# Three scan layers: rows of C read per state, from four copies in DRAM

**Trace summary.** How to read it: one execution, slowest core, us unless ns; L and a number is a source line. 1 busy time by engine, 2 the same in 40 slices (tenths; PEclk the granted TensorE clock), 3 DMA queues, 4 the chain that set the end, 5 groups by cost and what they waited for, 6 DMA issues and landing times.

```text
span 742.8 us, 12020 instructions
## 1 busy us (share of the span) xinstructions
PE 677.3 (91%) x3898; PEld 345.4 (47%) x3898; DVE 529.3 (71%) x837; ACT 434.3 (58%) x795; POOL 442.0 (60%) x410
## 2 busy tenths in 40 slices
PE   8799999999999998775988889889999999999997
PEld 6345454444544444332656656644343434344342
DVE  2699899999989899686458888567672735546271
ACT  4687887778798775732566666456361625435260
POOL 1688777778777777673666666456162635536250
PEclk8899999999999999886899999799999999999999
DMA  6366455435444543225000000099275362718100
GB/s 203 103 168 157 123 145 148 124 74 136 128 119 111 124 125 88 67 59 115 1 2 3 3 4 8 2 194 217 48 164 112 90 134 55 160 33 177 27 1 22
DMA packets 30510, 70.08 MB, mean 94 GB/s; under 512 B 4756, under 2 KB 20584, under 8 KB 30056
## 3 DMA queue, kind: packets, MB, share of 16 engines
q1 hardware_dynamic: 29848, 68.58, 38.6%
q10 hardware_dynamic: 592, 0.63, 0.3%
HBM read 66.77 MB, written 2.43 MB: 93 GB/s over the span
## 4 chain that ended last, share of the span: by engine, by line
PE 44%; DVE 6%; ACT 3%; DMA 1%; issue 1%; POOL 0%; SPq 0%; DVEq 0%; POOLq 0%; ACTq 0%
PE pair L914 22%; PE pair L1000 11%; PE pair L828 3%; ACT big L1311 2%; PE pair L877 2%; PE pair L843 2%; PE pair L891 1%; DMA big<-dispatched 1%; PE pair L795 1%; PE pair L853 1%; PE pair L900 1%; PE pair L906 1%; DVE big L1694 1%; DVE big L1695 1%; DVE big L1706 0%
## 5 line engine op out<-in xcount | busy, mean ns | idle before, releaser
L2000 POOL TENSOR_TENSOR hidden<-xs,big 128x502 f32<-128x502 f32 (+1 forms) x96 | 111.7, 1167 | 135.3 <-PE pair L914 117.2
L1378 ACT ACTIVATE tmp<-pair 128x502 f32<-128x502 f32 (+1 forms) x192 | 102.5, 587 | 113.9 <-PE pair L914 113.8
L2026 POOL TENSOR_TENSOR big<-big 94x512 f32<-94x512 f32 (+3 forms) x120 | 89.1, 780 | 44.8 <-DVE big L1755 44.8
L1847 DVE TENSOR_TENSOR big<-pair,tmp 128x502 f32<-128x502 f32 (+1 forms) x144 | 91.2, 675 | 30.5 <-ACT tmp L1378 25.3
L1525 DVE TENSOR_TENSOR_SCAN pair<-tmp,pair 128x750 f32<-128x750 f32 (+1 forms) x56 | 95.9, 1712 | 8.4 <-ACT tmp L1096 8.0
L914 PE MATMUL pair<-xs,w 64*128 64x502 f32 (+1 forms) x384 | 98.5, 588 | 0.0
L914 PE MATMUL pair<-hidden,w 64*128 64x502 f32 (+1 forms) x384 | 97.2, 581 | 1.1 <-POOL hidden L2000 1.0
L1872 POOL TENSOR_TENSOR big<-big,work 128x750 f32<-128x750 f32 (+1 forms) x28 | 45.8, 1635 | 71.9 <-ACT big L1070 71.9
L537 PE MATMUL pair<-big,work 128*128 128x512 f32 x112 | 61.6, 632 | 3.9 <-DVE work L1540 3.9
L1000 PE MATMUL pair<-big,w 128*64 128x502 f32 (+1 forms) x288 | 61.5, 584 | 0.0
L914 PEld LDWEIGHTS pair<-hidden,w 64*128 64x128 f32 x384 | 37.5, 186 | 44.6 <-issue 42.3
(11 more groups left out here) (202 smaller groups left out, 1309.6 us busy)
## 6 DMA issues: line engine op xcount, KB each, us to landing
big<-dispatched SPq DMA_DIRECT2D x40, 502.0 KB, 6.7
spread<-rowsd SPq DMA_DIRECT2D x46, 375.0 KB, 5.8
spread<-rowsd SPq DMA_DIRECT2D x52, 187.5 KB, 3.4
big<-in_x SPq DMA_DIRECT2D x12, 375.0 KB, 6.4
big<-dispatched SPq DMA_DIRECT2D x8, 498.0 KB, 5.9
spread<-rowsd SPq DMA_DIRECT2D x8, 374.0 KB, 4.7
w<-in_w SPq DMA_DIRECT2D x5, 512.0 KB, 6.7
big<-in_x SPq DMA_DIRECT2D x1, 1500.0 KB, 8.0
```

The lines of the kernel that those rows point to most:

```text
L1378: act.activation(sT[i % 4][:, 0:w], bank[BANK1[i]][:, 0:w], ACT.Silu).then_inc(silu_a, 1)
L1847: v.tensor_tensor(hidT[i % FF][:, 0:hi - lo], bank[BANK2[i]][:, 0:hi - lo], sT[i % 4][:, 0:hi - lo], ALU.mult)\
L2000: pool.tensor_tensor(xw[e % 4][:, 0:hi - lo], xs[:, lo:hi], wx[:, e, 0:hi - lo], ALU.mult)\
L2026: ins = eng.tensor_tensor(dst.rearrange("p u (h f) -> p u h f", f=HF)[:, :, :, at:at + m], t[:, :, :, 0:m], t[:, :, :, k:D], ALU.mult)
```

**Starting point.**

- time, median of 3 runs: 753.95 us (745.65 to 754.58)
- profiled execution: 744.59 us, span 742.8 us
- VectorE busy over the span: 529.3 us (71%)
- TensorE busy over the span: 677.3 us (91%)
- VectorE busy, 133 to 184 us: 47.10 of 51.00 us
- GpSimd busy, 133 to 184 us: 40.82 of 51.00 us
- sync queue, 40 to 390 us: wait for writes to `rowsd` ahead of L441: 21.4 us, 23 times

**Task.**

```python
def _ssm_layer(x, A_log, Dp, W_dbc, W_dt, b_dt):
    A = -jnp.exp(A_log)
    dbc = jnp.einsum('ble,ce->blc', x, W_dbc)
    delta, Bm, Cm = jnp.split(dbc, [DT_RANK, DT_RANK + N_STATE], axis=-1)
    delta = jax.nn.softplus(jnp.einsum('blr,er->ble', delta, W_dt) + b_dt)
    dA = jnp.exp(delta[..., None] * A)
    dBx = (delta * x)[..., None] * Bm[:, :, None, :]
    ...
    _, hs = jax.lax.associative_scan(combine, (dA, dBx), axis=1)
    y = jnp.einsum('blen,bln->ble', hs, Cm)
    return y + Dp * x
```

**Modification.**

`rowsd` holds four copies of every row; each write has a source that repeats four times, and each spread reads 16 partitions from each copy instead of 64 from one. The rows of C are spread per state: for every unit two transfers for state 0 and then two for state 1, each with a semaphore of its state, instead of two transfers that hold both states. The read of a state waits for its own row alone. (The very first unit had its own two semaphores before; it now goes the common way.)

```diff
@@ -175,7 +175,8 @@
         rowsT = [sb(f"rows{i}", [128, 375]) for i in range(2)]
         Ct = [spread[:, 1500 * i:1500 * i + 1500].rearrange("p (j t) -> p j t", j=STATIC) for i in range(2)]
         St = two(3000, 750, spread)
-        rowsd = nc.dram_tensor("rowsd", (2, 6, 750), F32, kind="Internal").ap()
+        COPIES = 4
+        rowsd = nc.dram_tensor("rowsd", (COPIES, 2, 6, 750), F32, kind="Internal").ap()
         wdtc = sb("wdtc", [128, LAYERS])
         minus1 = sb("minus1", [128, 1])
         gsel = [sb(f"gsel{k}", [128, 128]) for k in range(2)]
@@ -249,8 +250,9 @@
         sum_g, cor_g, dl_g, u_g = sem("sum_g"), sem("cor_g"), sem("dl_g"), sem("u_g")
         yp_g, xa_g = sem("yp_g"), sem("xa_g")
         rw_d = sem("rw_d")
-        c_d, s_d = ([sem(f"{k}_d{i}") for i in range(2)] for k in "cs")
-        c0_d, rs0_a = sem("c0_d"), sem("rs0_a")
+        c_d = [[sem(f"c_d{i}{j}") for j in range(STATIC)] for i in range(2)]
+        s_d = [sem(f"s_d{i}") for i in range(2)]
+        rs0_a = sem("rs0_a")
 
         dec_v, dec_p, dec_a = sem("dec_v"), sem("dec_p"), sem("dec_a")
         more_p, more_a, more_v, more_g = sem("more_p"), sem("more_a"), sem("more_v"), sem("more_g")
@@ -411,13 +413,14 @@
 
             def landed(k):
 
-                if EVENTS[k][0] == 0:
-                    sp.wait_ge(c0_d, 32)
-                for m, sems in zip(EVENTS[k], (c_d, s_d)):
-                    if m is not None and m >= Z_OF:
-                        sp.wait_ge(s_d[m % 2], 32 * ((m - Z_OF) // 2 + 1))
-                    elif m is not None:
-                        sp.wait_ge(sems[m % 2], 32 * (m // 2 + 1))
+                c_of, s_of = EVENTS[k]
+                if c_of is not None and c_of >= Z_OF:
+                    sp.wait_ge(s_d[c_of % 2], 32 * ((c_of - Z_OF) // 2 + 1))
+                elif c_of is not None:
+                    for j in range(STATIC):
+                        sp.wait_ge(c_d[c_of % 2][j], 32 * (c_of // 2 + 1))
+                if s_of is not None:
+                    sp.wait_ge(s_d[s_of % 2], 32 * (s_of // 2 + 1))
 
             def spread_rows(k):
 
@@ -429,8 +432,9 @@
                     if m is not None:
                         half = unit(m % Z_OF)[2] // 2
                         for c in range(2):
-                            sp.dma_start(rowsd[i, row:row + count, half * c:half * c + half],
-                                         rowsT[i][at + 32 * c:at + 32 * c + count, 0:half]).then_inc(rw_d, 16)
+                            sp.dma_start(rowsd[:, i, row:row + count, half * c:half * c + half].rearrange("r k h -> k r h"),
+                                         rowsT[i][at + 32 * c:at + 32 * c + count, 0:half].unsqueeze(1)
+                                         .to_broadcast([count, COPIES, half])).then_inc(rw_d, 16)
                 sp.wait_ge(rw_d, written)
                 c_of, s_of = EVENTS[k]
 
@@ -439,25 +443,20 @@
                     after(sp, relu_a, m - 1)
                     for b in range(2):
                         sp.dma_start(St[m % 2][64 * b:64 * b + 64, 0:w],
-                                     rowsd[i, row + b:row + b + 1, 0:w].to_broadcast([64, w])).then_inc(s_d[m % 2], 16)
-
-                def first_c_rows():
-                    w = unit(0)[2]
-                    for j, done in enumerate((c0_d, c_d[0])):
-                        for b in range(2):
-                            sp.dma_start(Ct[0][64 * b:64 * b + 64, j, 0:w],
-                                         rowsd[i, 2 * b + j:2 * b + j + 1, 0:w].to_broadcast([64, w])).then_inc(done, 16)
+                                     rowsd[:, i, row + b, 0:w].unsqueeze(1).to_broadcast([COPIES, 64 // COPIES, w]))\
+                            .then_inc(s_d[m % 2], 16)
 
                 def c_rows(m):
                     w = unit(m)[2]
                     after(sp, hc_v, STATIC * (m - 1))
-                    for b in range(2):
-                        sp.dma_start(Ct[m % 2][64 * b:64 * b + 64, :, 0:w],
-                                     rowsd[i:i + 1, 2 * b:2 * b + 2, 0:w].to_broadcast([64, STATIC, w]))\
-                            .then_inc(c_d[m % 2], 16)
+                    for j in range(STATIC):
+                        for b in range(2):
+                            sp.dma_start(Ct[m % 2][64 * b:64 * b + 64, j, 0:w],
+                                         rowsd[:, i, 2 * b + j, 0:w].unsqueeze(1).to_broadcast([COPIES, 64 // COPIES, w]))\
+                                .then_inc(c_d[m % 2][j], 16)
 
                 if c_of == 0:
-                    first_c_rows()
+                    c_rows(c_of)
                 if c_of is not None and c_of >= Z_OF:
                     z_row(c_of - Z_OF, 0)
                 if s_of is not None:
@@ -1526,10 +1525,7 @@
 
             def read(n, j):
                 p, _, w, _ = unit(n)
-                if n == 0 and j == 0:
-                    v.wait_ge(c0_d, 32)
-                else:
-                    v.wait_ge(c_d[n % 2], 32 * (n // 2 + 1))
+                v.wait_ge(c_d[n % 2][j], 32 * (n // 2 + 1))
                 v.wait_ge(sc_v, STATIC * n + j + 1)
                 if n > 1 and TAKES[n - 2]:
                     v.wait_ge(pl_p, TAKEN[n - 2])
```

**Predicted.** VectorE was taken to bound the scans; of its 8.2 us of waits for C rows, 1 to 2 us would be saved, perhaps 6. With earlier runs at 746 and 754 us, the likeliest time was 751 us, range 741 to 755.

**Effect.** The edit cost 21.2% of the run time.

The changed kernel takes 906.64 us (median, 901.51 to 911.91) where the kernel before, timed beside it, takes 747.51 us (745.13 to 754.58): a ratio of 1.2115, 95% interval 1.2066 to 1.2165. The profiled execution has a span of 908.6 us.

A forecast was written before the change was run, and what follows sets the result against it.

The forecast's parts named there:

- The landing time: Scan stage, VectorE's first read: the first C row there some 2.4 us sooner, landing in 3.4 against 5.8 us.
- The price of the writes: Sync queue, scans: four times the packets in small writes and two more issues per unit, allowed half a microsecond.
- the prediction's example: Scan stage, VectorE's first read at 131.07: a 1.43 us wait for C rows, once per phase, expected to vanish.
- The wait for GpSimd: Phase ends: VectorE, 1.4 us earlier, waits for GpSimd's u; large waits give about 0.2 us each.
- The way to the slower side: Scans: fourfold write lands some 4 us later, first rows 1.6 us later, about 765 us; slower by over 2%: 0.03.
- VectorE sets the pace of the scans: Scan stage, about 45 to 285 us: VectorE works almost back to back; its removable C-row waits are 8.2 us.

**Why the prediction was wrong.**

The main cause of the 159 us: each spread of a row from DRAM onto 64 partitions became a transfer whose source has a leading dimension of 4 (four copies, 16 partitions from each), and it then ran as 4 parts, on 4 DMA engines instead of 16. A unit has 6 such transfers of 64 packets, 96 per engine at 119 ns (the median), 11.4 us of packets; with some 5 us that they don't fill, among them the write that must land ahead of the next spreads, a unit takes 16.45 us, where the kernel before took 10.72. The difference of 5.73 us over 28 units is 160 us, and 159.1 were measured. Turning the two dimensions alone (16 groups outside, four copies inside) brought 906.64 us back to 745.67; the 4 groups alone, on a single copy, took 914.5 us; two groups took 1202.23 us.

Point by point:

- **The landing time.** The prediction had a read wait for two transfers of 187.5 KB that land in 3.4 us, instead of two of 375 KB that land in 5.8, and so had the first row of C there some 2.4 us sooner. This is the step that failed. The 3.4 us were read from transfers of the same size with the source as 64 partitions x 750; the new ones have the source as 4 x 16 x 750. The prediction took the size over and passed by the shape. With the shape of the change the row came later: where a read waited, a median of 10.0 us after the issue, against 7.1 before, and VectorE's wait at its reads rose from 8.3 to 120.4 us. With 16 groups outside a transfer landed in 3.5 us, the wait fell to 2.1 us, and at the three reads that still waited the row came 4.0 to 5.5 us after the issue. So the split by state does shorten the wait, nearly as forecast, as long as the engines are all there.
- **The price of the writes.** Half a microsecond was allowed for fourfold packets in the small writes and two more issues per unit. With 16 groups outside the wait for a write cost 0.9 us more per unit (1.9 against 1.0), and from the start of the write to the issue of the first C row it took 4.7 us instead of 3.3 (medians). So the term was too small even there, though the 2.4 us covered it in most units. Not in all: at the read that had waited 1.43 us at 131.07, the prediction's example, the C rows were issued 1.1 us later than before and 1.28 us of the wait remained. In the changed kernel the wait for a write was 7.9 us, since it stood behind the spreads.
- **The wait for GpSimd.** The prediction let little of the gain reach the end, since at a phase end VectorE's next load, at 140.29, would need the u (the step size times x) that GpSimd finishes just then. Wrong too, and hidden by the large loss. That load is the second of its unit; the first, which needs the same u, had run at 136.57, before GpSimd began the u in question at 138.89. The u of that unit had been made in the unit before.

```profile
136.57 0.93 DVE L1518 TENSOR_TENSOR pair<-pair,big 128x750 f32<-128x750 f32 x1
```

With 16 groups outside, the wait of 1.47 us at the read of 88.57 is gone, and what VectorE did next stayed early: the read that had stood at 98.62 us started at 98.25, though the read at 82.75, three reads ahead of it, still stood 1.1 us later than before (81.63). No new wait for GpSimd shows. Of the 6.2 us of waits that this kernel saved at its reads, 3.8 us reached the end: its last read starts at 331.01 instead of 334.79 us, and its span is 739.0 instead of 742.8. Some went in the first units, where the longer writes delayed the rows of the step size (ScalarE's wait for them rose from 5.6 to 7.9 us in all). These are one profiled execution of each; the medians, 745.67 and 748.44, lie 2.8 us apart, and the interval of their ratio, 0.9929 to 1.0007, allows for no difference at all.

- **The way to the slower side.** The prediction's strongest one, a fourfold write that lands some 4 us late, for about 765 us, had the right place (a late write ahead of the spreads) and the wrong cause and size: with one copy in 4 groups the writes were as late as with four (208.4 us of waiting over 26 writes, against 204.3), some 7 us each above the kernel before.

That VectorE sets the pace of the scans fits the kernel before and the one with 16 groups outside, where it was busy for 220.0 of 239 and 221.6 of 235 us and most of a wait saved there reached the end. In the changed kernel the spreads on four engines set it.

**What to carry to other kernels.**

When a transfer's access pattern changes, read its leading dimension as well as its bytes: the landing time of another transfer of the same size is a price only if the leading dimension is alike. Put a dimension that 16 divides outside and the copies or repeats inside; the bytes and the packets of the rows are the same, and here it was worth 161 us (906.64 to 745.67). The sign of it here was a DMA share that stayed near 4 or 2 of 16 engines (0.26 with 4 groups, 0.14 with 2) while compute waited for DMA, and that other transfers, a small write (7.9 us of waiting instead of 1.0) and a load of inputs (12.3 us to landing instead of 6.4), were late as well.

**What the runs showed of the hardware.**

- The number of packets of a spread under way at once followed the leading dimension of its source, 2, 4, 8 and 16, and so did the number of 4-byte packets per spread. With 4 it made little difference whether the groups were copies in DRAM or a repeat of one row (906.64 us with four copies, 914.5 us in one run with one).
- Four places in DRAM instead of one didn't make the packets shorter: in the two kernels with 4 groups the median packet of a row took 119 ns with four copies and 120 ns with one. With all 16 at once it took 155 ns, so by these medians 16 packets at once moved a row about 3 times as fast as 4 did, and not 4 times.
- TensorE's granted clock fell with the pace of the scans, without having more to do there: it was 1.00 of 2.4 GHz with 16 groups outside (45 to 280 us), 0.82 on average with 4 groups and 0.71 with 2, part of the time at 1.2 GHz; there its matmuls waited for the reads. One group of its matmuls went from a mean of 632 ns in the kernel before to 800 ns with 4 groups and back to 637 ns with 16. It isn't what started the loss, as turning the dimensions alone brought both back; what it added wasn't tried (VectorE's wait for the matmuls ahead of one of its products rose from 6.2 to 28.5 us).
